# One-hots in bf16 stored lane by lane, and eight walk blocks beside each of 45 chunks, in a graph network kernel

### What is the reference?

```python
# 12500 nodes, 400000 edges sorted by dst, 64 features, 32 relations
h_proj = einsum('nd,rde->rne', h, relation_weight)
t_r = h_proj[etype, src]; h_r = h_proj[etype, dst]
att = sum(t_r * tanh(h_r + efeat), axis=-1)
att_exp = exp(att - seg_max(att)[dst]); a = att_exp / segment_sum(att_exp, dst)[dst]
h_nb = segment_sum(h[src] * a[:, None], dst)
out = leaky_relu((h + h_nb) @ res_w1.T) + leaky_relu(h * h_nb @ res_w2.T)
x = layernorm(x + out)
# second layer: degrees of src and dst, counted by histograms in the kernel
rst = segment_sum((x / out_deg)[src], dst) / in_deg
x = layernorm(x + rst)
```

### Which lines change?

`lo` and `hi` are stored with the edge as the innermost index, and both inputs of their compares are now bf16 tensors in SBUF (before: an f32 row of numbers in PSUM and int32 digits in SBUF). The numbers 0 to 127 are compared as 4 runs of 32, those to 97 as 7 runs of 14, against digits from which the start of the run was taken. TensorE reads the one-hots with a stride of 50 elements. 45 chunks instead of 55 are far, with eight walk blocks instead of six, so that 80 chunks are near.

```diff
-FAR = 55
+FAR = 45
-PER = 6
+PER = 8
...
-            iota_ps, weight = banks[:, 1, 0:P], banks[:, 3, BANK - 32:BANK - 32 + G]
+            weight = banks[:, 3, BANK - 32:BANK - 32 + G]
...
-            lo = sb(c2, "lo", [P, 2 * G, P], BF16)
-            hi = sb(c2, "hi", [P, 2 * G, NB], BF16)
+            lo = sb(c2, "lo", [P, P, 2 * G], BF16)
+            hi = sb(c2, "hi", [P, NB, 2 * G], BF16)
+            LO_RUN, HI_RUN = 32, 14
+            LO_PARTS, HI_PARTS = P // LO_RUN, NB // HI_RUN
+            counting = sb(c2, "counting", [P, LO_RUN, 2 * G], BF16)
...
+            rest_lo = sb(c2, "rest_lo", [P, LO_PARTS, 2 * G], BF16)
+            rest_hi = sb(c2, "rest_hi", [P, HI_PARTS, 2 * G], BF16)
...
+                        for k, rest, off, parts in ((0, rest_lo, off_lo, LO_PARTS), (1, rest_hi, off_hi, HI_PARTS)):
+                            last = nc.vector.tensor_tensor(
+                                rest[:, :, :], digit[:, k, :, :].rearrange("p g e -> p (g e)").unsqueeze(1).to_broadcast([P, parts, 2 * G]),
+                                off[:, :].unsqueeze(2).to_broadcast([P, parts, 2 * G]), ALU.subtract)
+                        link.then(last)
                         if later(c):
                             dve.wait_ge(onehot_used, c)
-                        for k, (hot, width) in enumerate(((lo, P), (hi, NB))):
+                        for hot, rest, run_of, parts in ((lo, rest_lo, LO_RUN, LO_PARTS), (hi, rest_hi, HI_RUN, HI_PARTS)):
                             last = nc.vector.tensor_tensor(
-                                hot[:, :, :], iota_ps[:, 0:width].unsqueeze(1).to_broadcast([P, 2 * G, width]),
-                                digit[:, k, :, :].rearrange("p g e -> p (g e)").unsqueeze(2).to_broadcast([P, 2 * G, width]),
+                                hot.rearrange("p (a b) e -> p a b e", b=run_of),
+                                counting[:, 0:run_of, :].unsqueeze(1).to_broadcast([P, parts, run_of, 2 * G]),
+                                rest[:, :, :].unsqueeze(2).to_broadcast([P, parts, run_of, 2 * G]),
                                 ALU.is_equal)
                         last.then_inc(onehot_ready, 1)
...
+                        if far:
+                            picks(c, 3)
                         if later(k):
                             dve.wait_ge(rows_ready, k)
...
                         if far:
-                            picks(c, 5)
+                            picks(c, 6)
+                            picks(c, 7)
...
                             take_found(PER * c + 2, 0)
+                            take_found(PER * c + 3, 1)
                         act.wait_ge(run_ready, k + 1)
...
                         if far:
-                            take_found(PER * c + 3, 1)
                             take_found(PER * c + 4, 0)
+                            take_found(PER * c + 5, 1)
+                            take_found(PER * c + 6, 0)
...
-                                last = nc.tensor.matmul(hist[:, e * NB:(e + 1) * NB], lo[:, 2 * g + e, :], hi[:, 2 * g + e, :],
+                                last = nc.tensor.matmul(hist[:, e * NB:(e + 1) * NB], lo[:, :, 2 * g + e], hi[:, :, 2 * g + e],
```

More of the change, by code:

```diff
@@ L802, in _ @@
                     for n in range(12, 20):
-                        for u in range((n - 12) * 5, min((n - 11) * 5, UC)):
+                        for u in range((n - 12) * 6, min((n - 11) * 6, UC)):
                             pool.indirect_dma_start(
@@ L988, in gnn_program @@
             digit = sb(c2, "digit", [P, 2, G, 2], I32)
-            lo = sb(c2, "lo", [P, 2 * G, P], BF16)
-            hi = sb(c2, "hi", [P, 2 * G, NB], BF16)
+            lo = sb(c2, "lo", [P, P, 2 * G], BF16)
[3 more added lines that the diff above has]
+            counting = sb(c2, "counting", [P, LO_RUN, 2 * G], BF16)
+            off_lo = sb(c2, "off_lo", [P, LO_PARTS], I32)
+            off_hi = sb(c2, "off_hi", [P, HI_PARTS], I32)
+            rest_lo = sb(c2, "rest_lo", [P, LO_PARTS, 2 * G], BF16)
+            rest_hi = sb(c2, "rest_hi", [P, HI_PARTS, 2 * G], BF16)
             zero = sb(c2, "zero", [P, BANK], BF16)
@@ L1129, in _ @@
                     link_far, link_near, plan = Steps(dve, vstep), Steps(dve, vstep_near), Steps(dve, pstep)
-                    SETUP, FAR_STEPS, NEAR_STEPS = 5, 15, 14
+                    SETUP, FAR_STEPS, NEAR_STEPS = 7, 16, 15
                     nc.vector.memset(found[:, 1, 0:D], 0.0)
                     nc.vector.memset(zero[:, :], 0.0).then_inc(init_done, 1)
-                    nc.vector.tensor_copy(iota_ps, iota_row[:, 0:P])
+                    nc.vector.tensor_copy(counting[:, :, :], iota_row[:, 0:LO_RUN].unsqueeze(2).to_broadcast([P, LO_RUN, 2 * G]))
+                    nc.vector.tensor_scalar(off_lo[:, :], iota_row[:, 0:LO_PARTS], float(LO_RUN), None, ALU.mult)
+                    link_far.then(nc.vector.tensor_scalar(off_hi[:, :], iota_row[:, 0:HI_PARTS], float(HI_RUN), None, ALU.mult))
                     link_far.then(nc.vector.tensor_scalar(lane[:, :], iota_col[:, 0:1], 1.0, None, ALU.add))
@@ L1208, in back @@
                         if far:
-                            picks(c, 3)
+                            picks(c, 4)
                         nc.vector.tensor_copy(add_t[:, :, 0], in_rows(run, W, before)[:, :, before])
@@ L1222, in back @@
                         if far:
-                            picks(c, 4)
+                            picks(c, 5)
                         dve.wait_ge(keep_ready, k + 1)
```

### Where does the old version spend its time?

The page is one execution under the profiler, slowest core; times in us unless marked ns, Lnnn a source line. Parts: engine busy times, 40 slices in busy tenths (PEclk is TensorE's granted clock), DMA queues, the critical chain, the costliest instruction groups (busy, mean ns, idle before and its releaser), DMA issues. The chain is left out here.

```text
span 10924.3 us, 84007 instructions
## 1 busy us (share of the span) xinstructions
PE 3523.1 (32%) x19595; PEld 3070.1 (28%) x19596; DVE 5364.2 (49%) x5501; ACT 2353.4 (22%) x2118; POOL 7981.0 (73%) x8066
## 2 busy tenths in 40 slices
PE   5477777777777774111111113000000000000001
PEld 2266666666666664111111113000000000000001
DVE  4455555555555557999999997211111111111113
ACT  3211111111111111111111113222222222222221
POOL 2477777777777777777777776677777777777776
PEclk8755555555555555555555555555555555555555
DMA  9866666666666665444444442111111111111112
GB/s 361 290 171 173 172 171 171 172 175 173 174 171 172 171 171 144 120 117 120 114 119 120 118 118 72 45 53 53 53 50 53 53 53 50 53 53 53 50 53 51
DMA packets 1326816, 1318.59 MB, mean 121 GB/s; under 512 B 1051704, under 2 KB 1097432, under 8 KB 1313706
## 3 DMA queue, kind: packets, MB, share of 16 engines
q1 hardware_dynamic: 1037881, 748.08, 24.3%
q0 software_dynamic: 251552, 361.81, 13.3%
q10 hardware_dynamic: 37344, 208.28, 4.9%
HBM read 774.28 MB, written 543.26 MB: 121 GB/s over the span
## 5 line engine op out<-in xcount | busy, mean ns | idle before, releaser
L1109 POOL DMA_INDIRECT gs<-table,idx_s x3125 | 3268.9, 1046 | 1086.4 <-issue 960.4
L1455 POOL DMA_INDIRECT gy<-ytab,idx x3125 | 2948.5, 944 | 1011.6 <-issue 952.1
L1399 PEld LDWEIGHTS banks<-win,pick 128*125 128x125 f32 x9900 | 2131.0, 331 | 304.9 <-issue 290.1
L1399 PE MATMUL banks<-win,pick 128*125 (+1 forms) x9900 | 2136.7, 415 | 101.4 <-DVE pick L1167 98.7
L1490 DVE TENSOR_TENSOR_SCAN run<-keep,add 128x1664 f32<-128x1664 f32 (+1 forms) x126 | 453.2, 3597 | 3013.7 <-ACT add L1520 3013.7
L1113 POOL DMA_INDIRECT gd<-table,idx_d x1375 | 1442.0, 1049 | 419.1 <-issue 419.1
L540 PE MATMUL ps_cm<-tail,mask_m 128*128 128x64 f32 x196 | 43.6, 423 | 4004.4 <-DVE mask_m L475 4004.4
L1382 PE MATMUL banks<-hi,lo 128*128 128x98 bf16 x6250 | 502.7, 273 | 2121.9 <-DVE hi L1153 2121.9
L540 PEld LDWEIGHTS ps_cm<-tail,mask_m 128*128 128x128 f32 x196 | 42.3, 331 | 4005.7 <-DVE mask_m L475 4005.7
L1382 PEld LDWEIGHTS banks<-hi,lo 128*128 128x128 bf16 x6250 | 491.6, 140 | 2135.0 <-DVE hi L1153 2135.0
L1153 DVE TENSOR_TENSOR lo<-banks,digit 128x6400 bf16<-128x6400 f32 x125 | 853.1, 6824 | 395.2 <-PE banks L1382 386.4
(11 more groups left out here) (238 smaller groups left out, 4313.3 us busy)
## 6 DMA issues: line engine op xcount, KB each, us to landing
proj_d<-found SPq DMA_DIRECT2D x330, 512.0 KB
win<-table SPq DMA_DIRECT2D x660, 240.0 KB
table<-rows SPq DMA_DIRECT2D x98, 1536.0 KB, 10.7
sums<-rowbuf ACTq DMA_DIRECT2D x124, 825.0 KB, 5.3
ef<-in_edge_attr_dram SPq DMA_DIRECT2D x125, 800.0 KB, 4.4
sums<-rowbuf ACTq DMA_DIRECT2D x124, 800.0 KB, 3.4
keyb<-step_keys SPq DMA_DIRECT2D x330, 234.4 KB
gd<-proj_d SPq DMA_DIRECT2D x70, 800.0 KB, 5.7
```

What stands on the lines that cost most here:

```text
L1109: pool.indirect_dma_start(out=gs[:, s, g, :], out_offset=None, in_=table_vec, in_offset=bass.IndirectOffsetOnAxis(ap=idx_s[:, s, g:g + 1], ...
L1399: nc.tensor.matmul(acc[k][0:MT, bass.ds(slots[t] * D, D)], pick[:, k, t * MT:(t + 1) * MT], win[:, k, bass.ds(at_w, 1), :].rearrange("p o ...
L1455: pool.indirect_dma_start(out=gy[:, s, g, :], out_offset=None, in_=ytab, in_offset=bass.IndirectOffsetOnAxis(ap=idx[:, s, g:g + 1], axis=0 ...
```

### How long did it take before?

| what | value |
|---|---|
| time, median of 3 runs | 10929.7 us (10929.56 to 10931.88) |
| the profiled execution's own time | 10926.12 us |
| its span | 10924.3 us |
| GpSimd busy over the span | 7981.0 us, 73% |
| VectorE busy over the span | 5364.2 us, 49% |
| far stretch, 640 to 4200 us: VectorE / GpSimd busy | 2080 / 2760 of 3560 us |
| near stretch, 4600 to 5500 us: VectorE / GpSimd busy | 832 / 669 of 900 us |
| one compare that makes `lo` (6400 elements a partition) | 6824 ns, x125 |
| one compare that makes `hi` (4900 elements a partition) | 5250 ns, x125 |
| gather of the second layer, mean of one | 944 ns, x3125 |

### What happened to the run time?

Slower: a run takes 8.2% more time than it did.

The changed kernel takes 11828.87 us (median of 8 runs, 11818.11 to 11834.12) against 10930.6 us for the kernel before on the same chips: 8.2% slower, ratio 1.0821, interval 1.0809 to 1.0833. The forecast was 11270 us, range 11010 to 11470. The profiled execution has a span of 11815.4 us.

The account below looks back on a forecast made before the run. Both halves of the attention stage were taken to run at the pace of GpSimd's gathers. 45 × 77 + 80 × 38.2 = 6521 us, 338 us more than before, all else within a few us: 11270 us, range 11010 to 11470.

Parts of the forecast that it names:

- The near chunk: Near chunks, GpSimd's gathers: 31.2 + 2.5 for slower gathers + 4.5 for holding by bf16 compares = 38.2 us, against 34.9.
- The bf16 compares: Compares on VectorE: bf16 should take about half of 6.8 + 5.3 us, which frees VectorE.
- the far chunk: Far chunk with eight blocks: 78 to 82 us, less some 3 for earlier one-hots, so 77 us, against 68.0.
- The first term: Far chunk: VectorE's 6.8 us a chunk of waiting for gathers was taken as all the slack there is.
- The third term: Far chunk: earlier one-hots were to take some 3 us off the 78 to 82 us.
- The second term: Far chunk: two more walk blocks were to add 17 to 21 us.
- The strongest way to the other side: Gathers not held: near chunk 33.7 us, far chunk 75 us, about 10820 us; chance of faster by over 0.2%: 0.14.

### Why was the prediction wrong in size?

The direction, slower, was right. The forecast of 11270 us missed 11829 us by 559 us, and the range ended at 11470.

**The main cause of the measured outcome** is that two more walk blocks lengthened each far chunk by 20.6 us. With 45 far chunks of eight blocks in place of 55 of six, and the one-hots as before, a far chunk took 88.4 us instead of 67.8, and the kernel was 623 us slower. Moving ten chunks to the near side saves only 10 × (67.8 - 34.9) = 329 us, against 45 × 20.6 = 927 us for the longer ones: 598 us of the 623. With the new one-hots alone, in 55 chunks of six blocks, the kernel was 385 us slower. The two together give 898 us, less than their sum of 1008 us. In the whole change GpSimd waits 17 us in each far chunk for indices, so there the held gathers no longer set the length. In the account by chunks of the whole change, the far ones cost 45 × (90.1 - 67.8) = 1003 us, the near ones 80 × (37.6 - 34.9) = 216 us, and the ten moved give back 329 us: 890 us.

**The near chunk was right, mechanism and size.** The prediction said that compares with both inputs in SBUF would hold GpSimd's gathers, and that a near chunk would come to 38.2 us whatever VectorE saves. It measured 37.6 us, against 34.9 before, at a mean gather of 1.20 us, against 1.04. That is 4.0 us of holding a chunk, where 4.5 were forecast. With one input of the compares in PSUM as f32 the gather was back at 1.04 us and the chunk at 35.5 us, although the compares then lasted 6.8 and 5.3 us, not 3.5 and 2.7. The Trainium skill, SBUF — State Buffer, section "Who interferes with whom", says that a VectorE instruction with two SBUF inputs contends with a GpSimd instruction that reads SBUF. By that rule, the trace agrees: a gather that began 0.7 us into the 3.49 us compare took 3.65 us, not 0.94.

**The bf16 compares took about half, as said**: 3.49 and 2.70 us from 6.82 and 5.25. The Trainium skill, VectorE: DVE Perf Modes, section "Mode 2×_1P — pack two bf16 into one 32-bit read", gives two results a cycle for 16-bit data at a step of one; the halving here agrees. It bought little in the near chunk, which runs at GpSimd's pace: GpSimd's wait for indices fell from 1.6 to 0.3 us a chunk, and VectorE then waited 298 us of 1200 for gathers.

**The step that failed is the far chunk, forecast at 77 us, measured at 90.1.** From 67.8 us before (68.0 in the forecast) the prediction took off slack, added two blocks and took off a gain from the new one-hots:

| term | forecast | measured |
|---|---|---|
| slack in the six-block chunk | 6.8 us | about 0.9 us (13 of the 50 gathers left out: 50 us less in 55 chunks) |
| two more blocks, slack not taken off | 17 to 21 us | about 21.5 us (20.6 us of added length and the 0.9) |
| the new one-hots | 3 us less | 1.7 us more (88.4 to 90.1 us) |

Of the 13.1 us missed, the slack is 5.9, the one-hots are 4.7 and the blocks, against 19 in the middle of their range, 2.5.

The first term was read on the wrong engine. VectorE waited 6.8 us a chunk for gathers, and the prediction called that all the slack there is. But VectorE was not the walk's bound: TensorE's blocks, its histogram products, its issue time (in which it waits for nothing that the profile shows) and its waits for ScalarE's copies already filled the chunk to within about 1 us of GpSimd's 67.8. In the kernel before with 13 of 50 gathers left out of each far chunk, VectorE's wait vanished and the time fell by only 50 us; TensorE's wait for copies grew in its place, from 2.1 to 3.7 us a chunk.

The third term had the sign wrong. In the changed kernel a histogram product reads its one-hots with a step of 50 elements, and a chunk's 50 products took 9.4 us of TensorE's time, not 4. The prediction did not price that. Read without the step, the products took 3.9 us and the far chunk 88.2 us. That is 1.9 us less than 90.1 and not 5.5, since 3.1 us more of issue time appeared behind the products. It is also as long as with eight blocks and the old one-hots (88.4), so the earlier one-hots by themselves gained next to nothing. The Trainium skill, Advanced Engine Details and Errata, section "SBUF Cachelines", tells of a penalty where each access falls in another line of 16 bytes. The step here is 100 bytes, and the longer products (365 against 268 ns) are in agreement with it; the weight loads, which read with the same step, took 145 against 139 ns.

The second term was a little too small, and part of it was order, not work. In the kernel before TensorE waited for a copy once in each far chunk (52 waits in 52.5 chunks of the stretch); with eight blocks, and the one-hots as before, it did so twice (81 in 40.3). In the changed kernel's far stretch, the block behind such a wait started after 4.0 to 5.3 us of issue, and the other blocks that follow a block after 0.5 to 1.8 us. When the copy for the third block was taken ahead of the exponentials on ScalarE, one of the two waits went (42 waits in 41.8 chunks), the far chunk fell from 90.1 to 85.3 us and the time by 225 us. What the sequencer does in that issue time is open; the loading of the blocks' registers stands there in the program, but it was not tried.

**The strongest way to the other side** was that the gathers would not be held and the far chunk would be 75 us. Neither came about.

### What carries over to other kernels?

Slack is read on the engine whose work will grow, here TensorE, by its own idle time and what ends it; a wait of another engine in the same loop may vanish without shortening anything. Before work is moved onto a stage, measure its length with the present bound lightened: here leaving out 13 of the 50 gathers of a far chunk showed in one run that there was room for about 1 us, not for two blocks. And an operation made twice as fast can still cost time, if its inputs now lie where it holds up the engine that sets the pace.

### What did the runs show of the hardware that was not expected?

- TensorE, at the lower clock level of 1.2 GHz (granted clock 0.50 in the changed kernel's far stretch, 0.52 in that of the kernel without the stride), took 9.4 us for 50 products of 128x98 bf16 one-hots read with a step of 100 bytes, and 3.9 us for the same number of neighbouring elements. The weight loads' own durations hardly changed, 145 against 139 ns in the same stretch; the products' did, 365 against 268 ns.
- A wait of TensorE costs more than itself. Where the last product of a block waited 4.85 us for a copy, the next block's first product came after 4.18 us of issue. Blocks that had not waited were followed by 0.5 to 0.9 us in the same chunk. It hardly matters how long the wait was: after one of 1.21 us, at 2573.69, the issue time was 5.12 us. From 700 to 4100 us of this kernel it was 4.0 to 5.3 us after such waits, and 0.5 to 1.8 us otherwise:

```profile
2552.05 0.69 PE L1424 MATMUL banks<-found,ident 128*128 x2 [4.85 <-ACT found L1338]
2556.91 1.03 PE L1414 MATMUL banks<-zero 128*128 128x512 bf16 x2 [4.18 <-issue]
...
2564.00 0.67 PE L1424 MATMUL banks<-found,ident 128*128 x2
2565.21 1.03 PE L1414 MATMUL banks<-zero 128*128 128x512 bf16 x2 [0.55 <-issue]
```
